# One block of gated cross attention and a ternary FFN: weights of the FFN loaded later, their sums partly on GpSimd, u scaled in columns

## The edit

- `FcLoads` moves behind the first two stacks in the queue. Each of the two weights has a semaphore of its own, so ScalarE can take the absolute values of `fc_in` before `pj_in` has landed; the first step moves into block0, the second to the end of block1.
- GpSimd adds the chunks of the absolute values (new step `ChunkSums`); the products with ones then take one chunk instead of 2 and 8. `pj_part` takes the place of `u_in`.
- u is loaded once, as columns (`u_cols`, 64 KB instead of 512 KB), VectorE multiplies it there with the gate and the inverse scale and spreads it over the 128 columns of each tile; TensorE's turn in `sums` step 2 then gives the finished rows. ScalarE rounds them (`RowsHigh`), VectorE makes the remainders (`RowsLow`).
- Group 1's x is turned into the two banks of `bank_f`, which need no wait, instead of twice into `bank_x`.
- The scaling of Wo and bo (`GateOut`) moves ahead of the first bias; the comparisons of both weights (`OverHalf`) and the second `Ternary` come later in the list.

```diff
 # period(), before == 0 and before == 1
             (0, "Shift", 0), (0, "MaxRow", 0), (0, "ShiftLoad", 0),
-            (0, "XVal", 2), (0, "ValSum", 2),
             (1, "XTurn", 0), (1, "XTHigh", 0), (1, "XTLow", 0), (1, "XTurn", 1), (1, "XTHigh", 1), (1, "XTLow", 1),
+            (0, "XVal", 2), (0, "ValSum", 2), (0, "Absolute", 0), (0, "ChunkSums", 0),
             (0, "ResBias", 0), (2, "XLoad"),
         ]
-        block1[5:5] = [(0, "Sums", 0)]
-        block1 += [(0, "RowScale"), (0, "Signs", 0), (0, "OverHalf", 0), (0, "OverHalf", 1)]
-        block2 += [(0, "Ternary", 0), (0, "Sums", 1), (0, "Scales"), (0, "Signs", 1)]
-        block3[2:2] = [(0, "Sums", 2)]
-        block3 += [(0, "LowWeights", 0), (0, "LowWeights", 1), (0, "OverHalf", 2), (0, "OverHalf", 3)]
+        at = block1.index((0, "S2", 0))
+        block1[at:at] = [(0, "Sums", 0)]
+        block1 += [(0, "Absolute", 1), (0, "ChunkSums", 1), (0, "RowScale"), (0, "Signs", 0)]
+        at = block2.index((0, "AttnLow", 0)) + 1
+        block2[at:at] = [(0, "OverHalf", 0)]
+        block2 += [(0, "OverHalf", 1), (0, "Ternary", 0), (0, "Sums", 1), (0, "Scales"), (0, "Signs", 1)]
+        block3[2:2] = [(0, "Sums", 2), (0, "RowsHigh")]
+        at = block3.index((0, "AttnLow", 1)) + 1
+        block3[at:at] = [(0, "LowWeights")]
+        at = block3.index((0, "Stats2", 0)) + 1
+        block3[at:at] = [(0, "RowsLow")]
     if before == 1:
-        block0 = [(-1, "Ternary", 1)] + block0 + [(-1, "LowWeights", 2)]
-        block1 += [(-1, "LowWeights", 3)]
+        at = block0.index((-1, "AttnLow", 2)) + 1
+        block0[at:at] = [(-1, "OverHalf", 2)]
+        at = block0.index((-1, "OutSum", 2)) + 1
+        block0[at:at] = [(-1, "OverHalf", 3)]
+        block0 += [(-1, "Ternary", 1)]
 # stages_before()
-            (1, "XLoad"), (0, "FirstMask"), (0, "FcLoads"), (0, "Gates"),
+            (1, "XLoad"), (0, "FirstMask"), (0, "Gates"), (0, "GateOut"),
 ...
-            (1, "CLoad"), (0, "Load", 0), (0, "LowLoads"), (0, "Absolute")]
+            (0, "FcLoads"), (1, "CLoad"), (0, "Load", 0), (0, "LowLoads")]
 # x_bank()
+            if isinstance(g, int) and g == 1 and n < 2:
+                return bank_f[:, n, :]
 # TensorE, sums()
                 if step == 0:
-                    pe.wait_ge(abs_made, 1)
+                    pe.wait_ge(parts_added, 1)
                     pe.wait_ge(consts_made, 1)
-                    pe.wait_ge(qk_biased, 2 * DC)
+                    pe.wait_ge(xt_lo_made, 4)
                     for n in range(2):
-                        mm = split_product(bank_f[:, n, :], [(ones[:, :], fc_abs[:, c, n * 512:(n + 1) * 512]) for c in range(DC)])
+                        mm = pe.matmul(bank_f[:, n, :], ones[:, :], half_scale[:, n * 512:(n + 1) * 512], start=True, stop=True)
 ...
-                    pe.wait_ge(inverse_made, 1)
+                    pe.wait_ge(u_scaled, 2)
                     for u in range(HC):
-                        mm = pe.matmul(bank_f[:, u // 4, (u % 4) * P:(u % 4 + 1) * P], fc_inverse[:, u:u + 1].to_broadcast([P, P]),
-                                       ident[:, :], start=True, stop=True)
+                        mm = pe.matmul(bank_f[:, u // 4, (u % 4) * P:(u % 4 + 1) * P],
+                                       pj_part[:, u // 2, (u % 2) * P:(u % 2 + 1) * P], ident[:, :], start=True, stop=True)
 ...
-                split_product(bank_f[:, 0, 0:D], [(ones[:, :], pj_abs[:, c, :]) for c in range(HC)])
+                pe.matmul(bank_f[:, 0, 0:D], ones[:, :], pj_part[:, 0, :], start=True, stop=True)
 # TensorE, x_turn()
-                if half == 0:
-                    need(pe, vals_made, SG * (g - 1) + 3)
-                elif not first_group(g):
+                if isinstance(g, int) and g <= 1:
+                    pass
+                elif half == 0:
+                    pe.wait_ge(vals_made, SG * (g - 1) + 3)
+                else:
                     pe.wait_ge(xt_lo_made, 2 * g + 1)
 # VectorE, scales()
-                dve.reciprocal(fc_inverse[:, :], fc_scale[:, :]).then_inc(inverse_made, 1)
+                dve.reciprocal(fc_inverse[:, :], fc_scale[:, :])
+                dve.tensor_scalar(u_cols[:, :, :], u_cols[:, :, :], gates[:, 2:3], None, ALU.mult).then_inc(u_scaled, 1)
+                dve.wait_ge(u_scaled, 1)
+                dve.tensor_tensor(pj_part[:, :, :].rearrange("p c (h a r) -> p (c h) a r", h=2, r=RANK),
+                                  u_cols[:, :, :].unsqueeze(2).to_broadcast([P, HC, P // RANK, RANK]),
+                                  fc_inverse[:, :].unsqueeze(2).unsqueeze(3).to_broadcast([P, HC, P // RANK, RANK]),
+                                  ALU.mult).then_inc(u_scaled, 1)
 # VectorE, the second half of the old low_weights()
+            def rows_low(g):
+                dve.wait_ge(rows_high, 1)
+                for q in (1, 3):
+                    rows = slice(32 * q, 32 * (q + 1))
+                    last = dve.tensor_tensor(u_rows[rows, :], bank_f[rows, :, :].rearrange("p a n -> p (a n)"),
+                                             u_rows[rows, :].bitcast(F32), ALU.subtract)
+                last.then_inc(low_made, 1)
 # GpSimd
+            def chunk_sums(g, n):
+                pool.wait_ge(abs_made, n + 1)
+                if n == 0:
+                    pool.tensor_tensor(half_scale[:, :], fc_abs[:, 0, :], fc_abs[:, 1, :], ALU.add).then_inc(parts_added, 1)
+                    return
+                pool.tensor_tensor(pj_part[:, :, :], pj_abs[:, 0:4, :], pj_abs[:, 4:8, :], ALU.add).then_inc(parts_added, 2)
+                pool.wait_ge(parts_added, 3)
+                pool.tensor_tensor(pj_part[:, 0:2, :], pj_part[:, 0:2, :], pj_part[:, 2:4, :], ALU.add).then_inc(parts_added, 1)
+                pool.wait_ge(parts_added, 4)
+                pool.tensor_tensor(pj_part[:, 0, :], pj_part[:, 0, :], pj_part[:, 1, :], ALU.add).then_inc(parts_added, 1)
```

More of the change, by code:

```diff
@@ L256, in build_block @@
 def build_block(nc, x, ctx_t, mask, g_xattn, g_ffn, wq, bq, wk, bk, wv, bv, wo, bo,
-                fast_b_t, w_fc_t, w_proj_t, u_t8, v, gate, out):
+                fast_b_t, w_fc_t, w_proj_t, u_c, v, gate, out):
     with ExitStack() as stack:
@@ L283, in build_block @@
         fc_inverse = sb("fc_inverse", [P, HC], F32)
+        u_cols = sb("u_cols", [P, HC, RANK], F32)
         pj_tern = sb("pj_tern", [P, HC, D], F32R)
@@ L348, in build_block @@
             scale_row = early_sb("scale_row", [P, HID])
-            u_in = early_sb("u_in", [P, HID])
+            pj_part = early_sb("pj_part", [P, HC // 2, D])
         sq_hi = sb("sq_hi", [P, HC, TOK], F32R)
@@ L376, in build_block @@
         w_loaded = [sem("wq_wk_loaded"), sem("wv_wo_loaded")]
-        fc_loaded = sem("fc_loaded")
+        fc_loaded = [sem("fc_loaded"), sem("pj_loaded")]
         small_loaded = sem("small_loaded")
@@ L390, in build_block @@
         abs_made = sem("abs_made")
+        parts_added = sem("parts_added")
         sums_made = sem("sums_made")
@@ L393, in build_block @@
         sums_read = sem("sums_read")
-        inverse_made = sem("inverse_made")
+        u_scaled = sem("u_scaled")
         row_scaled = sem("row_scaled")
         over_half = sem("over_half")
-        scales_made = sem("scales_made")
+        fv_rounded = sem("fv_rounded")
         tern_made = sem("tern_made")
+        rows_high = sem("rows_high")
         low_made = sem("low_made")
@@ L532, in fc_loads @@
             def fc_loads(g):
-                sp.dma_start(fc_in[:, :, :], w_fc_t.rearrange("(c p) n -> p c n", p=P)).then_inc(fc_loaded, 16)
-                sp.dma_start(pj_in[:, :, :], w_proj_t.rearrange("(c p) n -> p c n", p=P)).then_inc(fc_loaded, 16)
+                sp.dma_start(fc_in[:, :, :], w_fc_t.rearrange("(c p) n -> p c n", p=P)).then_inc(fc_loaded[0], 16)
+                sp.dma_start(pj_in[:, :, :], w_proj_t.rearrange("(c p) n -> p c n", p=P)).then_inc(fc_loaded[1], 16)
             def low_loads(g):
@@ L538, in low_loads @@
                 sp.dma_start(fb_in[:, :], fast_b_t).then_inc(low_loaded, 16)
-                sp.dma_start(u_in[:, :], u_t8).then_inc(low_loaded, 16)
+                sp.dma_start(u_cols[:, :, :], u_c).then_inc(low_loaded, 16)
             def store(g, pair):
@@ L589, in sums @@
                 if step == 2:
-                    pe.wait_ge(inverse_made, 1)
+                    pe.wait_ge(u_scaled, 2)
                     for u in range(HC):
-                        mm = pe.matmul(bank_f[:, u // 4, (u % 4) * P:(u % 4 + 1) * P], fc_inverse[:, u:u + 1].to_broadcast([P, P]),
-                                       ident[:, :], start=True, stop=True)
+                        mm = pe.matmul(bank_f[:, u // 4, (u % 4) * P:(u % 4 + 1) * P],
+                                       pj_part[:, u // 2, (u % 2) * P:(u % 2 + 1) * P], ident[:, :], start=True, stop=True)
                     mm.then_inc(sums_made, 1)
                     return
-                pe.wait_ge(abs_made, 2)
```

(49 more changed lines are left out.)

## The computation

```python
# x, ctx: (32, 128, 256) float32; 16 heads of depth 16
x = x + tanh(g_xattn) * attention(value=ctx, key=ctx, query=layernorm(x), mask)   # softmax, then @ Wo + bo
x = x + tanh(g_ffn)  * ffn(layernorm(x))

def bitlinear(x, w):                                  # w_fc (1024, 256), w_proj (256, 1024)
    scale = clip(mean(abs(w), axis=1, keepdims=True), 1e-5, None)
    tern  = clip(round(w / scale), -1, 1)
    return x @ (tern * scale).T

def ffn(x):
    h = bitlinear(x, w_fc) + gate * (x @ v.T @ fast_b.T @ u.T)   # u (1024, 16), v (16, 256)
    return bitlinear(maximum(h, 0) ** 2, w_proj)
```

## Baseline

| what | before |
|---|---|
| time, median of 3 runs | 481.88 us |
| profiled execution: its own time | 484.59 us |
| profiled execution: its span | 482.8 us |
| PE busy | 432.6 us (90%) |
| DVE busy | 294.4 us (61%) |
| ACT busy | 251.5 us (52%) |
| POOL busy | 182.4 us (38%) |
| mean granted TensorE clock over the span | 0.945 |
| granted clock, 120 to 360 us | 1.00 |
| last part of the first q stacks issued by (start 18.81 us, 2.64 us long) | 21.45 us |
| `q_stack<-qk` transfers, median from issue to landing | 2.0 us |

### One profiled run, no edit

One profiled execution on the slowest core, in us unless ns is written; L12 is line 12 of the kernel. 1 busy time (PEld: TensorE's weight loads), 2 busy tenths in 40 slices (PEclk: granted clock), 3 DMA queues, 4 the chain that ended last, 5 costly groups with the idle time before them and its releaser, 6 DMA issues.

```text
span 482.8 us, 13127 instructions
## 1 busy us (share of the span) xinstructions
PE 432.6 (90%) x4968; PEld 357.0 (74%) x4968; DVE 294.4 (61%) x621; ACT 251.5 (52%) x407; POOL 182.4 (38%) x204
## 2 busy tenths in 40 slices
PE   2437989689999999999999999999999999898986
PEld 2325568567778878887889777987888788677985
DVE  6424546756686468656775668546965465556543
ACT  3131462134674468436764577347735682377724
POOL 6110142403353345343535153434424262235544
PEclk9855899668999999999999999999999999999999
DMA  6951021014110421034102410151112111300001
GB/s 195 271 148 46 8 82 25 24 29 130 25 46 19 117 90 38 21 65 146 30 22 56 149 37 22 38 161 39 30 30 84 31 42 24 92 3 2 24 30 37
DMA packets 31386, 30.31 MB, mean 63 GB/s; under 512 B 6108, under 2 KB 28628, under 8 KB 31340
## 3 DMA queue, kind: packets, MB, share of 16 engines
q1 hardware_dynamic: 31084, 29.16, 21.6%
q10 hardware_dynamic: 256, 0.52, 0.5%
HBM read 16.80 MB, written 4.21 MB: 44 GB/s over the span
## 4 chain that ended last, share of the span: by engine, by line
PE 77%; DVE 7%; issue 5%; ACT 5%; DMA 3%; POOL 1%; ACTq 1%; DVEq 0%; POOLq 0%
PE bank_f L764 11%; PE bank_x L636 8%; PE bank_score L665 7%; PE bank_mix L701 7%; PE bank_score L685 6%; PE bank_f L791 5%; PE bank_mix L576 5%; PE bank_f L792 5%; PE bank_x L576 5%; PE bank_f L576 4%; PE bank_mix L708 3%; PE bank_f L767 3%; ACT relu L909 2%; DMA q_stack<-qk 2%; PE bank_x L617 1%
## 5 line engine op out<-in xcount | busy, mean ns | idle before, releaser
L1156 POOL TENSOR_TENSOR square<-relu 128x512 f32<-128x512 f32 (+1 forms) x72 | 75.1, 1045 | 85.0 <-ACT relu L909 82.3
L1038 DVE TENSOR_REDUCE maxima<-bank_score 128x8 f32<-128x1024 f32 x64 | 78.0, 1220 | 46.6 <-PE bank_score L665 46.6
L867 ACT ACTIVATE probs<-bank_score 128x1024 f32<-128x1024 f32 x64 | 62.0, 1020 | 16.7 <-PE bank_score L685 16.7
L909 ACT ACTIVATE relu<-bank_f,fc_scale 128x512 f32<-128x512 f32 (+1 forms) x72 | 45.5, 632 | 31.7 <-PE bank_f L767 31.7
L1095 DVE TENSOR_TENSOR sq_lo<-square,sq_hi 128x512 fp32r<-128x512 f32 (+1 forms) x72 | 46.0, 651 | 22.6 <-POOL square L1156 22.6
L1162 POOL TENSOR_TENSOR kept<-y,kept 128x256 f32<-128x256 f32 x32 | 23.7, 742 | 88.3 <-DVE y L1101 88.2
L665 PE MATMUL bank_score<-k_stack,q_stack 17*128 17x128 f32 x1024 | 39.9, 294 | 14.2 <-DMA q_stack<-qk 13.8
L791 PE MATMUL bank_f<-pj_tern,sq_hi 128*128 128x256 f32 x200 | 50.4, 291 | 0.0
L665 PEld LDWEIGHTS bank_score<-k_stack,q_stack 17*128 17x128 f32 x1024 | 33.6, 196 | 22.4 <-DMA q_stack<-qk 14.2
L792 PE MATMUL bank_f<-pj_tern,sq_lo 128*128 128x256 f32 x200 | 48.4, 281 | 0.0
L764 PE MATMUL bank_f<-nt_hi,fc_tern 128*128 128x512 f32 (+1 forms) x144 | 46.4, 403 | 0.0
(11 more groups left out here) (152 smaller groups left out, 872.0 us busy)
## 6 DMA issues: line engine op xcount, KB each, us to landing
x_in<-in_x SPq DMA_DIRECT2D x8, 512.0 KB, 3.9
c_in<-in_ctx_t SPq DMA_DIRECT2D x8, 512.0 KB, 4.7
res<-in_x SPq DMA_DIRECT2D x16, 256.0 KB, 2.8
out_x<-kept SPq DMA_DIRECT2D x16, 256.0 KB, 2.8
q_stack<-qk SPq DMA_DIRECT2D x112, 32.0 KB, 2.0
k_stack<-qk SPq DMA_DIRECT2D x112, 32.0 KB
q_stack<-max_rows SPq DMA_DIRECT2D x128, 2.0 KB
fc_in<-in_w_fc_t SPq DMA_DIRECT2D x1, 1024.0 KB, 7.2
```

Source lines behind the costliest of these rows:

```text
L867: act.activation(probs[:, 8 * t:8 * (t + 1), :].rearrange("p h t -> p (h t)"), bank_score[:, 2 * t:2 * t + 2, :].rearrange("p r n -> p (r ...
L909: act.activation(relu[:, u % 2, cols], bank_f[:, u % 2, 0:cols.stop - cols.start], ACT.Relu, scale=fc_scale[:, u:u + 1]).then_inc(relu_mad ...
L1038: dve.tensor_reduce(maxima[:, b, 0:HEADS].rearrange("p (j r) -> p r j", r=QUARTERS)[:, 2 * t:2 * t + 2, :], bank_score[:, 2 * t:2 * t + 2, ...
L1156: pool.tensor_tensor(square[:, u % 2, cols], relu[:, u % 2, cols], relu[:, u % 2, cols], ALU.mult).then_inc(square_made, 1)
```

## Measured

Run time went down by 2.5%.

The kernel after takes 469.27 us (median of 4 runs, 468.4 to 470.53) against 481.19 us for the kernel before, timed beside it (median of 4). The ratio is 0.9752, 95% interval 0.972 to 0.9783: 2.5% faster. The profiled span went from 482.8 to 468.7 us, which is 14.1 us; the medians differ by 11.9 us.

A forecast was written before the change was run, and what follows sets the result against it. The prediction took the first 115 us to be set by TensorE's order and what feeds it, with nothing changing from 120 us on. Its terms, 7 + 1.5 + 6.2 - 1.5 = 13.2 us, gave 468.7 us, range 462.5 to 475 us.

The forecast's parts named there:

- The landing of the stacks: First q stack, ahead of the first scores: with the FFN weights behind it, scores start near 24.5 us, gaining 7 us.
- The second x in its own banks: Second x turned into its own banks: drops the remainder's 0.70 us and the eviction ahead of it, gaining 1.5 us.
- The sums: Chunk sums on TensorE: 6.16 and 3.65 us should become 3.1 and 0.5 us with fewer products, gaining 6.2 us.
- VectorE's new work on u: Spreading u (about 1.3 us) before block3's last maxima, remainders (2.45 us) before the second norm; old work leaves; given nothing.
- The clock: TensorE's clock, already 0.50 from 30 to 45 us: shorter sums may let it rise later, losing about 1.5 us.
- The fall around the second norm: TensorE expected to idle and fall to 1.2 GHz near 80 to 95 us, as before; no separate gain or loss.
- The rival: TensorE at 1.2 GHz from 40 to beyond 90 us nearly doubles some 25 us of work: 486 us; slower given 0.02.

## Looking back

### Why the prediction was right

Right: the time and its sign. 468.7 us was forecast, 469.27 us measured, inside the range of 462.5 to 475 us. But terms missed on both sides and cancelled, so that it came out within 1 us was luck.

**The main cause** is that the first stacks of q (the DMA copies from which the first scores are taken) no longer stand behind the transfers of 2 MB of FFN weights, and that the x of the second group, turned into two banks of its own, leaves TensorE no waits between its two halves. The kernel before with just these two parts (and the absolute values of the weights taken behind that x) took 469.11 us, the whole change beside it 470.99 us, and the kernel before 483.53 us.

**The landing of the stacks, 7 us forecast for an earlier start of the first scores.** It held. The first scores were to start near 24.5 us and started at 22.89 us, 8.7 us earlier than before, of which 0.6 us came ahead of the stacks (the q stacks were issued at 18.15 instead of 18.75 us). With the weight loads put back ahead of the stacks, the scores fell back to 30.20 us and the kernel took 476.11 us, 6.8 us more by the medians and 5.6 us by the ratios. The Trainium skill, page "DMA: Bandwidth & Descriptors", section "Queues, rings and completion order", says that on each DMA engine the descriptors of a ring are consumed in their order; the two starts, 22.89 and 30.20 us, agree for the stacks that SyncE issues on the queue of the weights. That is only half of the stacks. ScalarE issues the other half on a queue of its own, on which no weights stand, and they were as late: 7.0 us from issue to landing (median) in the kernel before, against 6.8 us on SyncE's queue, and 2.6 against 2.5 us after. So order on one queue is not the whole cause. That the weights kept the DMA engines busy for both queues fits (their share was 1.02 from 15 to 30 us), but was not tested alone.

**The second x in its own banks, 1.5 us forecast.** Mis-sized: 3.8 us by the medians, 4.7 us by the ratios. With the one bank put back the kernel took 473.08 us, against 469.27 us. The forecast counted one wait, and there are two (1.50 and 1.41 us with the one bank put back), and it did not count what they do to the clock. TensorE was then still at 1.2 GHz when it came to the first sum, whose 4 products took 3.44 us instead of 1.99 us.

**The sums, 6.2 us forecast for fewer products on TensorE.** This is the step that failed. With all chunk sums back on TensorE the kernel took 471.15 us, 1.9 us more by the medians and 0.8 us by the ratios to the kernel before, which cannot be told from nothing. GpSimd's additions were to fit behind the absolute values, and TensorE waited for the first of them. The forecast took the 6.16 us of the first sum from a stretch at 1.2 GHz. With the waits ahead of it gone, the same 8 products took 3.63 us; the shortened sum takes 1.99 us and a wait of 1.17 us for GpSimd, so 0.5 us is left. The second sum does get 3.0 us shorter (0.70 us where it takes 3.72 us with all its products). Of this nothing is left at the first scores of sequence 3 in the first profile, where the clock fell to 1.2 GHz from 50 to 57 us (22.21 us to them from the second scores of sequence 0, against 22.25 before), and 2.0 us in a second one (20.20 us); the loss behind it, told next, is larger.

**VectorE's new work on u, nothing forecast.** Mis-sized too. The forecast looked for its cost at the last maxima and at the second norm. But the spreading of u also stands between the second sum and TensorE's turn of u's rows, and that stretch got longer: from the first scores of sequence 3 to the second scores of sequence 2 the kernel before needs 4.48 us, the changed one 7.73 us in one profile and 9.69 us in another. In the second TensorE idled 2.91 us for the spread, and the turn took 3.78 us at 1.2 GHz instead of 1.95 us. In the first TensorE did not wait; the 3.25 us come from the clock, which fell to 0.50 during the first scores of sequence 3, and the turn took 3.79 us. In all five profiles with the new way with u the turn took 3.67 to 3.79 us, in the three with the old one 1.95 us. What makes the clock fall there is open. Behind it more than that comes back: counted from the first scores of sequence 3 to the first FFN product, the changed kernel is 2.7 us shorter (41.45 against 44.14 us). This was read from the traces; no kernel was run with the work on u undone alone, so what the new way with u costs or gains on the whole stays open.

**The clock, 1.5 us lost by a later rise.** The sign was wrong for the first rise: it read 0.90 from 30 to 45 us, not 0.50. The shorter sums were to delay the rise, but it hung on the waits ahead of them: the kernel with only the loads moved and x in two banks, with all products of the sums, reads 0.92 there, and the changed kernel with the one bank put back reads 0.56. In the changed kernel the clock fell again behind that: 0.77 from 45 to 60 us and from 60 to 75 us, where the kernel before had 0.80 and 1.00. The fall around the second norm came as expected (0.77 from 75 to 90 us). The rival, TensorE at 1.2 GHz from 40 to beyond 90 us and a time of 486 us, did not come about: the clock read 0.77 there and the gains held.

Put together: 13.2 us forecast, 11.9 us measured by the medians. By the undone parts it is 6.8 us for the loads, 3.8 us for the banks, and 1.9 us for the sums (5.6, 4.7 and 0.8 us by the ratios). Such parts need not add up, as the kernel before shows: moving the loads alone gave it 4.6 us, and moving them with x in two banks and the absolute values behind it 14.4 us (483.53 less 469.11). How these last two share what they add is open; by the timelines they belong together, since ScalarE, with the absolute values ahead, could not evict an earlier x before about 33 us.

### What to carry to other kernels

When a small transfer sets the start of the work, issue the bulk that is needed later behind it, even where the order of use seems to allow either. Before a shortened product is counted as a gain, look at the granted clock of its stretch: work that took 6.16 us at 1.2 GHz was worth 3.6 us once the waits ahead of it were gone, and taking the waits away had already won the rest. And a product made shorter by another engine wins only if that engine's part isn't itself waited for, as GpSimd's was here for 1.17 us, and VectorE's for 2.91 us in one of two profiles.

### What the runs showed of the hardware

A small operation of VectorE can be held up by a long one of GpSimd. Scaling the 128x128 columns of u took 0.37 us in the first profile of the kernel after, when it began at 60.63 us, with GpSimd's `fc_tern` product (until 60.92 us) all but over:

```profile
56.39 4.53 POOL L1151 TENSOR_TENSOR fc_tern<-fc_in,fc_abs 128x2048 fp32r<-128x2048 f32 x1
...
60.63 0.37 DVE L978 TENSOR_SCALAR u_cols<-u_cols,gates 128x128 f32<-128x128 f32 x1
```

In the second profile of the same kernel it took 2.38 us, when it began at 59.74 us, in the middle of that product (57.54 to 62.05 us), and ended at 62.12 us, just behind it. In the three other profiles with this operation the product was over before it began, and it took 0.23 or 0.24 us. The Trainium skill, page "SBUF — State Buffer", section "Who interferes with whom", says that VectorE and GpSimd share one pair of SBUF ports, that a `tensor_scalar` may take it, and that "Issue order, not op shape, decides who blocks"; the two durations agree.

The kernel before has the same thing at its `half_scale`, which reads `scale_row` from SBUF while GpSimd makes `ct_lo`: 2.53 us, ending just behind it.

```profile
53.99 2.38 POOL L1132 TENSOR_TENSOR ct_lo<-c_in,ct_hi 128x1024 fp32r<-128x1024 f32 x1 [19.20 <-ACT ct_hi L844]
...
54.38 2.53 DVE L963 TENSOR_SCALAR half_scale<-scale_row 128x1024 f32<-128x1024 f32 x1
```

In the kernel after the same result is taken from PSUM and needs 1.22 us, with `ct_lo` running for the first 0.46 us of it. `scale_row`, taken from PSUM as well, lies wholly inside `ct_lo` there and needs 1.23 us, so these two were not held up.

```profile
36.84 2.36 POOL L1165 TENSOR_TENSOR ct_lo<-c_in,ct_hi 128x1024 fp32r<-128x1024 f32 x1
...
37.59 1.23 DVE L990 TENSOR_SCALAR scale_row<-bank_f 128x1024 f32<-128x1024 f32 x1 [1.33 <-PE bank_f L602]
...
38.74 1.22 DVE L992 TENSOR_SCALAR half_scale<-bank_f 128x1024 f32<-128x1024 f32 x1
```

One kernel's runs can lie on levels: ten runs of the kernel before with the loads moved alone took about 476.5, 478.0 and 480.3 us, with mean clocks near 0.960, 0.954 and 0.945, so a difference of 2 us between two medians of four runs says little here.
